# Three shared tiles ahead of the routed experts, routing tables built in pieces, LoRA in tile order with an unsplit fp32 second product

### Which function is being tuned?

```python
def _gemma_mlp(x, gate_w, up_w, down_w):
    g = jnp.einsum('bsh,hi->bsi', x, gate_w)
    u = jnp.einsum('bsh,hi->bsi', x, up_w)
    return jnp.einsum('bsi,ih->bsh', jax.nn.gelu(g, approximate=True) * u, down_w)

# x: (128, 32, 128) fp32, cond_8: (128, 8); 8 experts and one shared MLP, H = 128, I = 512
rw = jax.nn.softmax(cond_8, axis=-1)
w, sel = jax.lax.top_k(rw, 2)
w = w / w.sum(axis=-1, keepdims=True)
dense_w = jnp.zeros((B, E)).at[jnp.arange(B)[:, None], sel].add(w)
# x + sum over experts of dense_w * mlp_e(x) + shared mlp(x)
x = x + sum(dense_w[:, e, None, None] * _gemma_mlp(x, gate[e], up[e], down[e]) for e in range(8))
      + _gemma_mlp(x_in, shared_gate, shared_up, shared_down)      # x_in: x before this line
# LoRA over 8 adapters of rank 16, weighted by cond_8
out = jnp.einsum('btc,oc->bto', x, W_base) + b_base
h = jnp.einsum('btc,erc->bter', x, As)
lora = jnp.einsum('bter,eor,be->bto', h, Bs, cond_8)
x = x + out + lora * 2.0
```

### Which lines change?

Three tiles instead of two run through the shared MLP before the routed units. TensorE first runs ten matmuls on constants. The DMA order at the start is another: the first third of the shared weights goes on ScalarE's queue, tile 0 of x first on SyncE's. In units 0 and 1 the gated product is written over U in PSUM and split at once; the construction of the tables is cut into pieces that stand between the product and the split, with several small tables in PSUM, and it is no longer in one block ahead of unit 0's first product. The table matmuls stand in unit 1 instead of unit 0. In the end part, LoRA goes in the order of the tiles, two tiles in each of units 27, 28 and 29; pairs are added from three buffers. The weighted h goes to SBUF as fp32, and its product with B is a single fp32 matmul; tile 7 has fp32 matmuls throughout.

```diff
-FIRST = 2
+FIRST = 3
+WARM = 10
@@ sync
+            sp.dma_start(acc[:, 0:N], xT[:, 0:N]).then_inc(x0_in, 16)
             sp.dma_start(const_sb[:, 0:C_EARLY], const[:, 0:C_EARLY]).then_inc(const_in, 16)
-            load_shared(0)
-            sp.dma_start(acc[:, 0:N], xT[:, 0:N]).then_inc(x0_in, 16)
             load_shared(1)
@@ tensor: unit
                     if not first:
-                        pe.wait_ge(mul_done, q - 1)
+                        early = isinstance(v, int) and q < NB * FIRST + 2
+                        pe.wait_ge(alo_done if early else mul_done, q - 1)
@@ tensor: LoRA and start
+            def lora_in_products(t):
+
+                pe.wait_ge(zlo_done, t + 1)
+                if t > 0:
+                    pe.wait_ge(hw_done, t)
+                    pe.wait_ge(out_ready, t)
+                z = (z_hi[t % 2][:], z_lo[t % 2][:])
+                product(HB[:], lora[0], z, True, True).then_inc(h_done, 1)
+                product(OB[:], lora[1], z, True, False)
+
+            def lora_out_product(t):
+
+                pe.wait_ge(hw_done, t + 1)
+                pe.matmul(OB[:], lora_raw[:, 2 * P:], h_sb[t % 2][:], start=False, stop=True).then_inc(o_done, 1)
+
+            pe.wait_ge(warm_ready, 1)
+            for _ in range(WARM):
+                pe.matmul(OB[:, 0:P], g[3][:, 0:P], g[3][:, 0:P], start=True, stop=True)
...
-            unit(0, 0, "s", None, 0, t=0, after_step=[(1, table_products, ())])
+            unit(0, 1, "s", None, 0, t=0, after_gate=count_products)
...
+            unit(1, 0, "s", "s", 0, t=1, after_step=[(2, table_products, ())])
...
+            unit(2, 1, "s", "s", 0, t=2)
...
+            unit(26, 1, "s", "f", 2, t=3)
             pe.wait_ge(lora_split, 1)
...
+            for v, t in ((27, 0), (28, 2), (29, 4)):
+                steps = [(0, lora_out_product, (t - 1,))] if t > 0 else []
+                unit(v, (v + 1) % 2, "s", "s", 2, t=v - 23, after_step=steps + [
+                    (1, lora_in_products, (t,)), (2, lora_out_product, (t,)), (3, lora_in_products, (t + 1,))])
+            unit(30, 1, "s", "s", 2, t=7, after_step=[(0, lora_out_product, (5,))])
+            down(30, 1, "s", 2, 2, (sh_hi, sh_lo))
+            down(30, 1, "s", 2, 3, (sh_hi, sh_lo))
+
+            lora_in_products(6)
+            last = acc[:, cols(7)]
+            pe.wait_ge(y_done, ALL)
+            pe.matmul(G[0][:], lora_raw[:, 0:P], last, start=True, stop=True).then_inc(h_done, 1)
+            pe.matmul(U[0][:], lora_raw[:, P:2 * P], last, start=True, stop=False)
+            lora_out_product(6)
+            pe.wait_ge(hw_done, 8)
+            pe.matmul(U[0][:], lora_raw[:, 2 * P:], h_sb[1][:], start=False, stop=True).then_inc(o_done, 1)
@@ scalar
+            act.dma_start(w_raw[1][:, 0:CH], shared_w[:, 0:CH]).then_inc(shared_in[0], 16)
...
+            for v, t in ((27, 0), (28, 2), (29, 4)):
+                steps = [(1, output, (t - 1, OB))] if t > 0 else []
+                unit(v, (v + 1) % 2, between=steps + [
+                    (1, split_z, (t,)), (3, output, (t, OB)),
+                    (3, split_z, (t + 1,))])
+            unit(30, 1, between=[(1, output, (5, OB)), (2, split_z, (6,))])
+            high_part(first_step(30, "s") + NB - 1, 1)
+            output(6, OB)
+            output(7, U[0])
@@ vector: unit, early is v < FIRST
-                    dve.tensor_tensor(g[a][:], g[a][:], U[j % 2][:], ALU.mult).then_inc(mul_done, 1)
-                    if not (isinstance(v, int) and q == 0 or j == caught_up):
+                    dve.tensor_tensor(U[j % 2][:] if early else g[a][:], g[a][:], U[j % 2][:], ALU.mult
+                                      ).then_inc(mul_done, 1)
+                    if not (early or j == caught_up):
                         low_part(q - 1, (ring + j - 1) % NB)
                     for k, f, args in between:
                         if k == j:
                             f(*args)
+                    if early:
+                        low_part(q, a)
@@ vector: program
-            unit(0, 0, ring=0, between=[(0, experts, (0,)), (0, low_part, (0, 0)), (0, experts, (1,)),
-                                         (2, split_x, (TILES - 1, x_last_lo_done))],
-                 caught_up=1)
+            unit(0, 1, ring=0, between=[(0, keep_halves, ()), (0, number_fulls, ()), (1, compare_units, ()),
+                                         (2, name_experts, ()), (3, place_rows, ())])
+            unit(1, 0, ring=0, between=[(0, mark_slots, ()), (2, finish_shared, (0, 1, 0))])
...
+            def lora_steps(j, t):
+
+                return [(j, split_z, (t,)), (j, weigh_h, (t, HB))]
+
+            unit(27, 0, between=[(0, add_pairs, (0,)), (1, finish_shared, (26, 1, 3))] + lora_steps(1, 0)
+                 + [(2, add_pairs, (1,))] + lora_steps(3, 1))
+            unit(28, 1, between=[(0, add_pairs, (2,)), (1, finish_shared, (27, 0, 4))] + lora_steps(1, 2)
+                 + [(2, add_pairs, (3, 27))] + lora_steps(3, 3))
+            unit(29, 0, between=[(0, add_pairs, (4, 28)), (1, finish_shared, (28, 1, 5))] + lora_steps(1, 4)
+                 + [(2, add_pairs, (5, 29))] + lora_steps(3, 5))
+            unit(30, 1, between=[(0, add_pairs, (6,)), (1, finish_shared, (29, 0, 6, 7)), (2, add_pairs, (7,)),
+                                 (2, split_z, (6,))])
+            low_part(first_step(30, "s") + NB - 1, 1)
+            finish_shared(30, 1, 7, 8)
+            weigh_h(6, HB)
+            weigh_h(7, G[0])
```

More of the change, by code:

```diff
@@ L130, in moe_lora_kernel @@
         z_lo = [sb(f"z_lo{i}", [P, N], f32r) for i in range(2)]
[L131 to L137, removed]
+        h_sb = [sb(f"h_sb{i}", [P, N]) for i in range(2)]
+        pair, out_sb = ([w[:, i * N:(i + 1) * N] for i in range(3)] for w in w_raw)
+        PAIRS, OUTS = len(pair), len(out_sb)
         const_sb = sb("const_sb", [P, C_END])
@@ L187, in moe_lora_kernel @@
         HB, OB = bank("HB"), bank("OB")
+        POS = N - 3 * E * E
+        small = [D[0][:, k * E:(k + 1) * E] for k in range(E)]
+        ceil_count, odd_before, past_rest, start_again, at_full, apart, place, owner = small
+        tri = D[0][:, E * E:2 * E * E].rearrange("p (e f) -> p e f", f=E)
+        numbers = D[0][:, 2 * E * E:2 * E * E + E]
         cond_in, const_in, const_rest_in = sem("cond_in"), sem("const_in"), sem("const_rest_in")
@@ L319, in _ @@
                 sp.dma_start(cond_er[r:P:R, :], condT).then_inc(cond_er_in, 16)
-            with sp.Fori(4, 15, 2) as v:
+            with sp.Fori(FIRST + 2, LATE - 1, 2) as v:
                 fetch(v, 0, "h")
                 fetch(v + 1, 1, "m")
-            fetch(16, 0, "h")
-            fetch(17, 1, "m")
-            with sp.Fori(18, 23, 2) as v:
+            fetch(LATE, 0, "h")
+            fetch(LATE + 1, 1, "m")
+            with sp.Fori(LATE + 2, LATE + 7, 2) as v:
                 fetch(v, 0, "f")
                 fetch(v + 1, 1, "f")
[L328 to L332, removed]
+            fetch(LATE + 8, 0, "f")
+            for t in range(TILES):
+                sp.wait_ge(out_ready, t + 1)
+                sp.dma_start(outT[:, t * N:(t + 1) * N], out_sb[t % OUTS]).then_inc(stored[t % OUTS], 16)
             for i in range(OUTS):
@@ L367, in down, with first_product, unit @@
                     last.then_inc(down_done, 1)
-            def unit(v, par, this, before, ring, t=None, buf=None, after_step=()):
+            def first_product(w, rhs):
+                pe.wait_ge(x_hi_done, 1)
+                pe.wait_ge(sh_hi_done, 1)
+                pe.matmul(G[0][:], w[0][:, 0:P], rhs[0], start=True, stop=False)
+                pe.wait_ge(x0_lo_done, 1)
+                pe.matmul(G[0][:], w[0][:, 0:P], rhs[1], start=False, stop=False)
+                pe.wait_ge(sh_lo_done[0], 1)
+                pe.matmul(G[0][:], w[1][:, 0:P], rhs[0], start=False, stop=True).then_inc(gate_done, 1)
+            def unit(v, par, this, before, ring, t=None, buf=None, after_step=(), after_gate=None):
                 w = (sh_hi, sh_lo) if this == "s" else (w_hi[par], w_lo[par])
@@ L389, in unit @@
                         pe.wait_ge(gate_up_lo_done, 2 * r + 1 + blocks * j // 2)
-                    if j % 2 == 0 and isinstance(v, int) and v == 0:
-                        pe.wait_ge(sh_lo_done[j // 2], 1)
+                    if j == 2 and isinstance(v, int) and v == 0:
+                        pe.wait_ge(sh_lo_done[1], 1)
                     if not first:
                         pe.wait_ge(gelu_done, q - 1)
-                    for i in range(blocks):
+                    if isinstance(v, int) and q == 0:
+                        first_product(w, rhs)
+                    for i in range(blocks if not (isinstance(v, int) and q == 0) else 0):
                         c = 2 * (blocks * j + i) * P
@@ L415, in _, with count_products @@
             lora = [(lora_hi[:, k * P:(k + 1) * P], lora_lo[:, k * P:(k + 1) * P]) for k in range(3)]
[L417 to L436, removed]
```

(141 more changed lines are left out.)

294 lines of the change are left out of this document (87 added, 207 removed).

### Where does the old version spend its time?

The page is one execution under the profiler, slowest core; times in us unless marked ns, Lnnn a source line. Parts: engine busy times, 40 slices in busy tenths (PEclk is TensorE's granted clock), DMA queues, the critical chain, the costliest instruction groups (busy, mean ns, idle before and its releaser), DMA issues.

```text
span 273.3 us, 5160 instructions
## 1 busy us (share of the span) xinstructions
PE 254.9 (93%) x1200; PEld 212.1 (78%) x1200; DVE 238.4 (87%) x394; ACT 183.3 (67%) x332; POOL 154.3 (56%) x464
## 2 busy tenths in 40 slices
PE   1729999999999999999999999999999999999955
PEld 1528898888889888888888888888888888888743
DVE  4998899899998989899999999999788887888780
ACT  6616877877777777777776777776555566556534
POOL 0853992949495866717654456650049856156900
PEclk9968999999999999999999999999999999999967
DMA  6804333333333343433332113300000010110104
GB/s 183 301 0 141 127 114 123 115 117 116 115 128 129 137 155 125 132 117 119 115 115 110 45 76 115 115 1 0 1 2 1 0 40 0 41 38 1 38 2 153
DMA packets 7042, 23.96 MB, mean 88 GB/s; under 512 B 1136, under 2 KB 1648, under 8 KB 7024
## 3 DMA queue, kind: packets, MB, share of 16 engines
q1 hardware_dynamic: 7024, 23.76, 25.1%
HBM read 21.66 MB, written 2.10 MB: 87 GB/s over the span
## 4 chain that ended last, share of the span: by engine, by line
PE 86%; DVE 6%; POOL 2%; DMA 1%; POOLq 1%; issue 1%; ACT 0%; SPq 0%; DVEq 0%
PE D L340 10%; PE D L341 9%; PE G L340 9%; PE D L342 9%; PE G L341 9%; PE U L340 9%; PE G L342 9%; PE U L341 9%; PE U L342 9%; POOL w_raw L1035 2%; DMA acc<-xT 1%; PE OB L340 1%; PE OB L342 1%; PE OB L341 1%; POOLq L1025 1%
## 5 line engine op out<-in xcount | busy, mean ns | idle before, releaser
L555 ACT ACTIVATE g<-G 128x512 f32<-128x512 f32 x110 | 65.9, 599 | 66.4 <-PE G L342 50.9
L804 DVE TENSOR_TENSOR g<-g,U 128x512 f32<-128x512 f32 x110 | 75.4, 686 | 21.0 <-PE U L342 16.2
L985 POOL CAST xg<-x_hl 128x64 fp32r x256 | 74.8, 344 | 33.0 <-issue 33.0
L789 DVE TENSOR_TENSOR a_lo<-g,a_hi 128x512 fp32r<-128x512 f32 x110 | 78.6, 714 | 0.3 <-ACT a_hi L540 0.2
L540 ACT ACTIVATE a_hi<-g 128x512 fp32r<-128x512 f32 x110 | 68.7, 624 | 7.9 <-DVE g L804 7.9
L1035 POOL TENSOR_TENSOR w_raw<-y 128x32 f32 x128 | 40.0, 350 | 34.6 <-DVE acc L834 17.4
L784 DVE TENSOR_TENSOR w_lo<-w_raw,w_hi 128x512 fp32r<-128x512 f32 x62 | 44.0, 710 | 0.0
L535 ACT ACTIVATE w_hi<-w_raw 128x512 fp32r<-128x512 f32 x69 | 42.9, 622 | 0.0
L340 PE MATMUL D<-a_hi,w_hi 128*128 128x512 f32 (+1 forms) x92 | 33.5, 364 | 0.0
L341 PE MATMUL D<-a_lo,w_hi 128*128 128x512 f32 (+1 forms) x92 | 32.9, 358 | 0.0
L342 PE MATMUL D<-a_hi,w_lo 128*128 128x512 f32 (+1 forms) x92 | 32.8, 357 | 0.0
(11 more groups left out here) (191 smaller groups left out, 479.7 us busy)
## 6 DMA issues: line engine op xcount, KB each, us to landing
w_raw<-skill_w SPq DMA_DIRECT2D x23, 768.0 KB, 4.4
acc<-xT SPq DMA_DIRECT2D x8, 256.0 KB, 6.3
out_dram<-w_raw SPq DMA_DIRECT2D x8, 256.0 KB, 2.0
w_raw<-shared_w SPq DMA_DIRECT2D x3, 256.0 KB, 4.2
cond_er<-condT SPq DMA_DIRECT2D x16, 4.0 KB
const_sb<-const SPq DMA_DIRECT2D x1, 216.0 KB, 5.4
const_sb<-const SPq DMA_DIRECT2D x1, 195.5 KB, 2.9
lora_raw<-lora_w SPq DMA_DIRECT2D x1, 192.0 KB, 6.8
```

The lines of the kernel that those rows point to most:

```text
L555: act.activation(g[(ring + j) % NB][:], G[j % 2][:], ACT.Gelu_apprx_tanh).then_inc(gelu_done, 1)
L789: dve.tensor_tensor(a_lo[a][:], g[a][:], a_hi[a][:].bitcast(f32), ALU.subtract).then_inc(alo_done, 1)
L804: dve.tensor_tensor(g[a][:], g[a][:], U[j % 2][:], ALU.mult).then_inc(mul_done, 1)
L985: last = pool.tensor_copy(x[:, :, i * S:(i + 1) * S], x_hl[:, :, ds(row[i], S)])
```

### What were the times without the change?

| | |
|---|---|
| median of 3 runs | 271.95 us (271.85 to 276.12) |
| time of the profiled execution | 275.12 us |
| span of its profile | 273.3 us |
| TensorE (PE) busy | 254.9 us, 93% |
| VectorE (DVE) busy | 238.4 us, 87% |
| ScalarE (ACT) busy | 183.3 us, 67% |
| GpSimd (POOL) busy | 154.3 us, 56% |
| chain that ended last | PE 86%, DVE 6%, POOL 2%, DMA 1% |

### What was predicted before the run?

TensorE was taken to bound the kernel, busy without a gap outside the first 23 us and last 15. 272 - 5.5 (start) - 4 (end) + 13 (stalls) = 275.5 us, 275 as the likeliest, range 266.5 to 282.

### Faster or slower?

The kernel now needs 3.0% more time.

The changed kernel takes 280.98 us (median of 4 runs, 280.76 to 281.26). The kernel before, over the same four, takes 273.46 us (271.85 to 276.12). The ratio is 1.0296 with a 95% interval of 1.021 to 1.038: slower. The kernel before scatters by 4 us with its granted clock, which the last sections come back to; its executions with a mean granted clock of 0.987, the level at which the changed kernel runs too (0.986 to 0.988), take 271.4 to 273.3 us, median 272.05, and against those the change costs 9 us.

The account below looks back on a forecast made before the run.

Parts of the forecast that it names:

- The start: Start of the kernel: closing TensorE's 5.71 us idle for the tables and its slow matmuls gains about 5.5 us.
- The estimate of VectorE's pace: Units 0 and 1, tables in pieces: VectorE sets the pace, about 2.8 us a step, then 2.2 us.
- The stalls: Units 27 to 29: z split and read in one step; about 2.4 us at step 1, 2.0 at step 3, 13 us.
- VectorE's slack: LoRA weave: VectorE's slack doesn't help against the stalls, because its product waits for U of the same step.
- The end: End of the kernel: the 3.05 us wait for the last z and slow matmuls go; with dearer fp32, about 4 us gained.
- The clock: Risk: if the 2 us gaps bring the clock to its lower level, the time is 282 us or more.
- The fp32 products: LoRA's second products and tile 7: assumed 0.9 us each, against 0.69 for three fp32r ones.
- The other side: Stalls half as long, splits running ahead, start gaining 7 us: about 267 us or less, 264 at best; faster by over 2% 0.18.

### Why was the prediction right or wrong?

The forecast was 275 us, about 1% above before, with a range of 266.5 to 282 and a chance of 0.32 for slower by over 2%, 0.5 for within 2%. The measured 281.0 us lie in the range, but 1 us from its end, and in the class that was given 0.32. The mechanism was named and priced rightly; the term for the end was not.

The main cause of the outcome is the order of the LoRA work in units 27 to 29. The split of z (a tile of x for the LoRA, cut into a high and a low part) was put into the same step as the matmul that reads it, on engines that can't begin that step's work until TensorE has made its U. TensorE lost 1.9 to 2.5 us six times, 13.1 us from start to start, of which the list of waits shows 11.4. With the splits moved a step earlier, and nothing else, the kernel took 272.4 us instead of 281.0; with the output copy moved ahead of the gelu as well, 268.6 us, faster than the kernel before. By the profiles about 1.6 us of either difference lie in the start and are not of this order. And the kernel before with its own split moved a step later rose by 7.0 us between executions at like clock.

- The start, forecast as 5.5 us won because the tables no longer hold TensorE for 5.7 us: right in size, in part by luck. The first routed product came 2.7 us later with a tile of 8.2 us more ahead of it, 5.5 us won. But a slow stretch of 3.2 us that was not forecast costs 1.6 us there; with the splits of z earlier it was missing from the profile, and the start had won 7.1 us. And the gain isn't the tables' alone: before, the first 18 matmuls on the MLP ran at 0.43 us, in the changed kernel most run at 0.23, behind ten matmuls on constants and an earlier first product (5.82 us against 7.41). No run took these apart. The estimate of VectorE's pace didn't hold in detail: it was quicker in unit 0 (about 2.3 us a step, where 2.8 were forecast) and lost it in unit 1, where the marking of the slots took 3.1 us instead of about 1 and TensorE waited 1.9 us for it.
- The stalls, forecast as 2.4 us at step 1 and 2.0 at step 3 of three units, 13 us, because z is split in the step behind which it is read: right in mechanism, place and size. From start to start the trace has 2.3 to 2.5 and 1.9 to 2.0 us, 13.1 us together. That VectorE's slack would not help was right too: it was busy 4.6 to 6.5 us of each 10 there and waited for U.
- The end, forecast as 4 us won by removing the 3.05 us wait, the slow matmuls behind it, and more work by fp32 products: here the sum failed. 2.7 us of the 4 were the slow matmuls, and those are in the profiled execution of 275 us but, by all that the runs tell, not in the median of 272 from which the sum set out. With the idle time of the kernel before filled, no run was above 273.9 us, and the level of 272 stood; and with its z split late the same 3.04 us gap had matmuls 0.23 us apart behind it, at a mean clock of 0.988. No execution of the unchanged kernel at 272 has a trace. So at 272 there was most likely no clock to win back. From that base the end had 1.3 us to give. Besides, TensorE now loses 1.4 us ahead of the last two down blocks, where it lost 0.3, because no LoRA product stands there any more; that was not counted. This is the step that put the forecast at 275: apart from the stalls and their clock the end was worth nothing (0.2 us lost, 4 us forecast as won).
- The clock, forecast at 282 us or more if the 2 us gaps brought it down: named as a risk and left out of the likeliest sum. It came down in all four executions of the changed kernel (mean 0.986 to 0.988), and its price was put far too high: 6.5 us or more on top of 275.5, where its profile shows 1.6 us behind a stall and 1.6 us in the start. With the stalls filled by matmuls whose result is thrown away the kernel took 278.2 us, 2.8 us less.
- The fp32 products, forecast at 0.9 us each against 0.69 for three fp32r ones: 0.86 us in the rows. With fp32r products in their place the kernel took 281.2 us, 279.5 at like clock: no more than 1.5 us (one execution).
- The other side, 264 to 267 us if the stalls were half as long and the start won 7 us: the stalls were whole. Where they were taken away by order, 268.6 us came out, and 267.4 at best.

With these sizes the sum from 271.9 us reads: -5.5 for the start, with its slow stretch, -0.2 for the middle, +13.1 for the stalls, +1.6 for the clock behind one of them, and for the rest of the end +0.2 (3.3 us of the old wait gone, 1.7 us of fp32 work and 1.1 us at the last down product added, 0.7 us not placed): 281.1 us, and 281.0 were measured. The 0.7 us was set so that the sum closes.

### What carries over to other kernels?

When operations are woven into a software pipeline (the steps of several units overlapping on engines that each work in order), place each by the engine that reads it: here what was read at the end of step j had to be issued in step j-1 on every engine that makes it, since these engines couldn't start step j before the reader's own work in it. Check every operand of the reader, the freed buffer too: taking away the first wait only showed the second, 4.2 us that the first had hidden. And before a term is added to a median, see whether the profiled execution pays it and the median doesn't.

### What did the runs show of the hardware?

- Idle time of TensorE lowers its clock in some executions and not in others. The kernel before has one program and, in its trace, a 3.0 us gap ahead of its last tile; executions with a mean granted clock of 0.987 took 271.4 to 273.3 us, and those at 0.967 to 0.975 took 274.0 to 275.8. The kernel before with its z split late shows the gap too (3.04 us), and behind it matmuls 0.23 us apart. Shorter gaps did it too: in the changed kernel's profile the 1.2 GHz level begins 1.5 us behind the fifth of the z waits (five of 1.6 to 2.2 us in 37 us), and in the start 1.5 us behind one of 1.9 us. That second stretch is missing in three other profiles with the same 1.9 us wait. The Trainium skill, "TensorE: Matmul & The Clock Gate", in "HAM oscillation — how this bites in real kernels", tells of a kernel whose DMA waits of 3 to 5 us between bursts of matmuls put the array back to half rate each time; the traces agree in kind, with 0.43 against 0.23 us a matmul, but with shorter waits and not each time.
- While GpSimd splits x, some of VectorE's smallest operations grow. These are VectorE's rows of the kernel before, in a stretch where GpSimd runs five operations back to back (11.20 to 17.38 us):

```profile
14.99 1.18 DVE L744 TENSOR_TENSOR place<-at_full,moved 128x8 f32<-128x8 f32 x1
16.21 1.20 DVE L746 TENSOR_TENSOR place_k<-hot,place 128x16 f32<-128x16 f32 x1
```

The changed kernel has one operand of each in PSUM, and GpSimd is at the same work (13.95 to 22.89 us):

```profile
16.97 0.17 DVE L750 TENSOR_TENSOR D<-D,moved 128x8 f32<-128x8 f32 x1
17.18 0.17 DVE L751 TENSOR_TENSOR place_k<-hot,D 128x16 f32<-128x16 f32 x1
...
18.66 1.83 DVE L760 TENSOR_SCALAR at_slot<-const_sb,pos 128x312 fp32r<-128x312 f32 x2
20.42 1.35 DVE L761 CAST pos_rep<-pos 128x256 fp32r<-128x256 f32 x1
```

1.2 us became 0.17, though no run changed the place of this operand alone. The marking of the slots, which stayed in SBUF and now falls under GpSimd's work, went the other way: 0.68 us for the pair and 0.28 for the copy before, 1.83 and 1.35 now. The kernel before with its z split late, whose program in the start is that of before, shows it without another operand or place: its marking fell under GpSimd's work (11.89 to 18.11 us) and took 2.43 us for the pair, and the copy behind it 0.28. The Trainium skill, "SBUF — State Buffer", in "SBUF: two separate sides", says that GpSimd and VectorE share a port pair by an exclusive lock, taken by VectorE operations with two SBUF inputs (against a GpSimd operation that reads SBUF) or in a faster mode. The traces agree: the slow ones, 1.18 to 1.41 us each, have a length near one GpSimd operation (1.28 us), the second of the marking pair (1.41 of the 1.83 us) included. That the marking and the copy ran in such a mode no row shows.
